# Edge MLP of a graph network: one root and one affine instruction a unit, and index lists staged by SP's transfers

**Profile.** The page is one execution under the profiler, slowest core; times in us unless marked ns, Lnnn a source line. Parts: engine busy times, 40 slices in busy tenths (PEclk is TensorE's granted clock), DMA queues, the critical chain, the costliest instruction groups (busy, mean ns, idle before and its releaser), DMA issues. The chain is left out here.

```text
span 13164.7 us, 249756 instructions
## 1 busy us (share of the span) xinstructions
PE 7438.5 (57%) x53283; PEld 6638.2 (50%) x53485; DVE 6467.4 (49%) x18807; ACT 5700.8 (43%) x20909; POOL 8045.2 (61%) x8159
## 2 busy tenths in 40 slices
PE   5787777854444444444445985555552486444443
PEld 4666666644444444443335874444441386333343
DVE  6788787875555452222224883333334775222222
ACT  4777777753333330000004985555552375222222
POOL 4666676657777776777774006777773002777776
PEclk8999999976666666666667996777765798666666
DMA  2222222222222222222223223333338363222212
GB/s 68 59 61 60 58 61 59 60 60 77 78 77 78 76 75 58 52 52 51 52 52 62 75 72 102 104 102 103 101 103 67 93 167 97 52 52 52 52 52 57
DMA packets 911960, 950.69 MB, mean 72 GB/s; under 512 B 389311, under 2 KB 650396, under 8 KB 911772
## 3 DMA queue, kind: packets, MB, share of 16 engines
q0 software_dynamic: 260160, 534.29, 15.2%
q1 hardware_dynamic: 651740, 415.73, 13.0%
HBM read 813.62 MB, written 135.81 MB: 72 GB/s over the span
## 5 line engine op out<-in xcount | busy, mean ns | idle before, releaser
L656 POOL DMA_INDIRECT sum_sage_rows<-tabH,sum_sage_index_stage x3232 | 3059.2, 947 | 1172.0 <-issue 1005.3
L449 PE MATMUL sum_sage_acc<-sum_sage_rows,sum_sage_onehot 128*128 128x130 f32 (+1 forms) x8000 | 1725.1, 405 | 2097.6 <-DMA sum_sage_rows<-tabH,sum_sage_index_stage 2066.6
L449 PEld LDWEIGHTS sum_sage_acc<-sum_sage_rows,sum_sage_onehot 128*128 128x128 f32 x8000 | 1617.9, 310 | 2181.6 <-issue 2173.9
L1043 POOL DMA_INDIRECT mlp_ga<-tabA,mlp_index_stage x1616 | 1794.2, 1110 | 848.0 <-issue 478.5
L656 POOL DMA_INDIRECT sum_gcn_rows<-tabX,sum_gcn_index_stage x1616 | 1536.0, 951 | 1222.7 <-SPq L640 704.5
L414 DVE SCALAR_TENSOR_TENSOR sum_sage_onehot<-kept_dstF,kept_tile_base,sum_sage_iota_row 128x512 f32<-128x512 f32 x1000 | 734.7, 747 | 2488.3 <-PE sum_sage_acc L449 2436.8
L1823 POOL DMA_INDIRECT sorted_edges<-sort_record,sort_rank x1616 | 1575.4, 975 | 584.4 <-issue 486.8
L449 PE MATMUL sum_gcn_acc<-sum_gcn_rows_scaled,sum_gcn_onehot 128*128 128x128 f32 x4000 | 854.9, 403 | 1208.2 <-ACT sum_gcn_rows_scaled L678 1207.6
L449 PEld LDWEIGHTS sum_gcn_acc<-sum_gcn_rows_scaled,sum_gcn_onehot 128*128 128x128 f32 x4000 | 801.1, 307 | 1262.1 <-issue 1257.8
L414 DVE SCALAR_TENSOR_TENSOR sum_gcn_onehot<-kept_dstF,kept_tile_base,sum_gcn_iota_row 128x512 f32<-128x512 f32 x500 | 369.5, 747 | 1623.3 <-PE sum_gcn_acc L449 1621.4
L678 ACT ACTIVATE sum_gcn_rows_scaled<-sum_gcn_rows,kept_one_w 128x128 f32<-128x128 f32 x1616 | 494.1, 388 | 1500.9 <-DMA sum_gcn_rows<-tabX,sum_gcn_index_stage 1500.9
(11 more groups left out here) (409 smaller groups left out, 16763.8 us busy)
## 6 DMA issues: line engine op xcount, KB each, us to landing
sum_attention_values<-sorted_edges SPq DMA_DIRECT2D x101, 1024.0 KB
mlp_target_rows<-dst_row SPq DMA_DIRECT2D x202, 256.0 KB
sum_sage_source_rows<-src_row SPq DMA_DIRECT2D x202, 256.0 KB
sum_sage_rows<-tabH,sum_sage_index_stage POOLq DMA_INDIRECT x3232
query_sums_target_rows<-dst_row SPq DMA_DIRECT2D x202, 256.0 KB
sort_target_rows<-dst_row SPq DMA_DIRECT2D x202, 256.0 KB
sort_low_rows<-src_low_row SPq DMA_DIRECT2D x202, 256.0 KB
mlp_ga<-tabA,mlp_index_stage POOLq DMA_INDIRECT x1616
```

The costliest lines, as they stand in the source:

```text
L449: pe.matmul(self.acc[:, bank, 0:self.width], self.onehot[:, j, :], row(j), start=j == 0, stop=j == S - 1).then_inc(self.product_done, 1)
L656: pool.indirect_dma_start(data[:, q, j, 0:C], None, source, bass.IndirectOffsetOnAxis(ap=stage[:, q, j:j + 1], axis=0),).then_inc(landed[q ...
L1043: pool.indirect_dma_start(ga[:, p, j, :], None, tabA, bass.IndirectOffsetOnAxis(ap=stage[:, p, j:j + 1], axis=0),).then_inc(landed[p], 16)
```

**Timings so far.**

| what | value |
| --- | --- |
| time, median of 3 runs | 13155.57 us (13146.71 to 13156.12) |
| the profiled execution's own time, and its span | 13166.32 us, 13164.7 us |
| TensorE's mean granted clock over the span | 0.741 of full speed |
| 1100 to 2000 us, inside the edge MLP: busy of PE / DVE / ACT / POOL | 704.03 / 713.60 / 650.00 / 607.90 us of 900 |
| the same stretch: granted clock of TensorE, DMA share | 0.95, 0.22 |
| 3500 to 4000 us, in the stage behind: busy of PE / DVE / ACT / POOL | 242.63 / 263.01 / 195.62 / 372.04 us of 500 |

**Task.**

```python
h = jnp.maximum(_layernorm(x, axis=-1), 0.0)
source, target = (edge_index[0], edge_index[1])
ef = jnp.concatenate([x[source], x[target]], axis=1)      # x is h here
h = jax.nn.leaky_relu(layer_norm(ef @ w1 + b1, g1, be1), SLOPE)
h = jax.nn.leaky_relu(layer_norm(h @ w2 + b2, g2, be2), SLOPE)
h = h * edge_attr[:, None]
out = jax.ops.segment_sum(h, target, num_segments=N)
```

**Change tried.** SP now brings each unit's index list into `stage` with a DMA of its own, issued ahead of the unit's target rows, and ScalarE no longer copies it. Per layer, the root is taken once a unit, over both halves, behind the squares of the second half. The affine step is one instruction over both halves, so it waits for both turned halves, and the leaky step of either half waits for it.

```diff
--- before.py
+++ after.py
@@ -995,7 +995,7 @@
         m = Mem(nc, ctx, "mlp")
         ga = m.sb("ga", [P, 2, S, C])
         stage = m.sb("index_stage", [P, 2, S], I32)
-        staged, waited = m.sem("staged"), m.sem("waited")
+        staged, waited, indexed = [m.sem(f"staged{p}") for p in range(2)], m.sem("waited"), m.sem("indexed")
         y = m.sb("y", [P, 2, G, C])
         vT = m.sb("vT", [P, 2, G, P])
         zT = m.sb("zT", [P, 2, G, P])
@@ -1037,7 +1037,7 @@
                 pool.memset(z.SUM[:], 0.0).then_inc(cleared, 1)
 
                 def gathers(u, p):
-                    pool.wait_ge(staged, u + 1)
+                    pool.wait_ge(staged[p], parity_count(u, p))
                     pool.sem_inc(waited, 1)
                     for j in range(S):
                         pool.indirect_dma_start(ga[:, p, j, :], None, tabA,
@@ -1053,7 +1053,17 @@
                 sp.dma_start(rowsb[:, 0, :], g2.partition_broadcast(P)).then_inc(w_in, 16)
                 sp.dma_start(rowsb[:, 1, :], be2.partition_broadcast(P)).then_inc(w_in, 16)
                 sp.dma_start(rowsb[:, 2, :], b2.partition_broadcast(P)).then_inc(w_in, 16)
-                pairs(z, sp, lambda u, p: lookup.sync(sp, u, p, u_ready, 2), NS)
+
+                def indices(u, p):
+                    if not peeled(u):
+                        sp.wait_ge(u_ready, u * 2 - 2)
+                        sp.sem_inc(indexed, 1)
+                    sp.dma_start(stage[:, p, :], z.srcI[:, bass.ds(u * S, S)]).then_inc(staged[p], 16)
+
+                def lists(u, p):
+                    indices(u, p)
+                    lookup.sync(sp, u, p, u_ready, 2)
+                pairs(z, sp, lists, NS)
 
             @block.vector
             def _(dve):
@@ -1079,7 +1089,7 @@
                 dve.memset(ones16[:], 1.0).then_inc(w_ready, 1)
 
                 def normal1(u, p):
-                    dve.wait_ge(std1, u * 2 + 2)
+                    dve.wait_ge(std1, u + 1)
                     dve.reciprocal(rstd[:, :, 0, :], std[:, :, 0, :]).then_inc(r1, 1)
                     dve.wait_ge(r1, u + 1)
                     for q in range(2):
@@ -1091,14 +1101,14 @@
 
                 def leaky1(u, p, q):
                     g = u * 2 + q
-                    dve.wait_ge(v_ready, g + 1)
+                    dve.wait_ge(v_ready, u + 1)
                     if not opening(u):
                         dve.wait_ge(h_ready, g - 1)
                     dve.scalar_tensor_tensor(out=zT[:, q, :, :], in0=vT[:, q, :, :], scalar=SLOPE, in1=vT[:, q, :, :],
                                              op0=ALU.mult, op1=ALU.max).then_inc(z_ready, 1)
 
                 def normal2(u, p):
-                    dve.wait_ge(std2, u * 2 + 2)
+                    dve.wait_ge(std2, u + 1)
                     dve.reciprocal(rstd[:, :, 1, :], std[:, :, 1, :]).then_inc(r2, 1)
                     dve.wait_ge(r2, u + 1)
                     for q in range(2):
@@ -1127,21 +1137,19 @@
 
             @block.scalar
             def _(act):
-                def indices(u, p):
-                    if not peeled(u):
-                        act.wait_ge(u_ready, u * 2 - 2)
-                    act.activation(stage[:, p, :], z.srcI[:, bass.ds(u * S, S)], ACT.Copy).then_inc(staged, 1)
-
                 def root(u, q, layer, squares, var_sem, std_sem, used):
-                    g = u * 2 + q
+                    if q == 1 or not opening(u):
+                        act.wait_ge(var_sem, u * 2 + q)
                     for j in range(G):
                         ins = act.activation(junk[:, layer, j, :], squares[:, q, j, :], ACT.Square,
                                              accum_out=var[:, q, layer, j:j + 1])
                     ins.then_inc(var_sem, 1)
-                    act.wait_ge(var_sem, g + 1)
+                    if q == 0:
+                        return
+                    act.wait_ge(var_sem, u * 2 + 2)
                     if not opening(u):
                         act.wait_ge(used, u)
-                    act.activation(std[:, q, layer, :], var[:, q, layer, :], ACT.Sqrt, bias=z.eps[:], scale=1.0 / C
+                    act.activation(std[:, :, layer, :], var[:, :, layer, :], ACT.Sqrt, bias=z.eps[:], scale=1.0 / C
                                    ).then_inc(std_sem, 1)
 
                 def root1(u, p, q):
@@ -1153,13 +1161,11 @@
                     root(u, q, 1, psH, var2, std2, r2)
 
                 def affine1(u, p):
-                    for q in range(2):
-                        g = u * 2 + q
-                        act.wait_ge(t_ready, g + 1)
-                        if not opening(u):
-                            act.wait_ge(z_ready, g - 1)
-                        act.activation(vT[:, q, :, :], psT[:, q, :].rearrange("p (j e) -> p j e", j=G), ACT.Identity,
-                                       bias=cols[:, 1:2], scale=cols[:, 0:1]).then_inc(v_ready, 1)
+                    act.wait_ge(t_ready, u * 2 + 2)
+                    if not opening(u):
+                        act.wait_ge(z_ready, u * 2)
+                    act.activation(vT[:].rearrange("p q j e -> p (q j e)"), psT[:].rearrange("p q e -> p (q e)"),
+                                   ACT.Identity, bias=cols[:, 1:2], scale=cols[:, 0:1]).then_inc(v_ready, 1)
 
                 def weigh(u, p):
                     if not peeled(u):
@@ -1174,10 +1180,8 @@
                         act.sem_inc(weighted_ready, 1)
 
                 act.wait_ge(w_in, 6 * 16)
-                indices(0, 0)
-                indices(1, 1)
                 skewed(act, NS, (affine1, 1), (lambda u, p: root1(u, p, 0), 0), (lambda u, p: root2(u, p, 0), 1),
-                       (lambda u, p: root1(u, p, 1), 0), (lambda u, p: root2(u, p, 1), 1), (indices, -2), (weigh, 2))
+                       (lambda u, p: root1(u, p, 1), 0), (lambda u, p: root2(u, p, 1), 1), (weigh, 2))
 
             @block.tensor
             def _(pe):
@@ -1186,7 +1190,7 @@
                         g = u * 2 + q
                         pe.wait_ge(y_ready, g + 1)
                         if not opening(u):
-                            pe.wait_ge(v_ready, g - 1)
+                            pe.wait_ge(v_ready, u)
                         for j in range(G):
                             ins = pe.transpose(psT[:, q, j * P:(j + 1) * P], y[:, q, j, :], z.ident[:])
                         ins.then_inc(t_ready, 1)
```

**Effect.** The kernel now needs 1.1% less time.

The kernel after takes 13018.89 us (median of 3 runs, 12993.3 to 13025.9) against 13155.57 us before: ratio 0.9893, 95% interval 0.9871 to 0.9916, so 137 us less. The profiled execution spans 13017.2 us (13164.7 us before).

What follows compares the result with a forecast made beforehand. The prediction took the edge MLP to be bound by a ring, no engine full, with GpSimd's gathers waiting for late-staged indices. 13155 - 120 - 35 + 20 gave 13020 us, range 12880 to 13120.

Steps and rivals of the forecast that it cites:

- three terms: Edge MLP: 120 us saved by earlier gathers, 35 us by less ScalarE work, 20 us given back by the merged affine.
- Staging the indices earlier lets the gathers start earlier: Edge MLP, GpSimd's gathers: indices no longer wait behind ScalarE's four roots, 120 us saved.
- SP's lists land 2 to 4 us sooner: Edge MLP staging: SP's transfer starts when the buffer is free and lands 2 to 4 us before ScalarE's copy would.
- part of TensorE's wait for gathered rows would remain: Edge MLP: gathers at 11.3 us stay slower than VectorE's single-visit unit of about 10.6 us, so some waiting stays.
- a ceiling of 240 us: Edge MLP: the most that late gathers cost, TensorE's 126 us wait over 202 units plus slower work; about half returns.
- A late gather costs nearly twice its wait: Edge MLP, TensorE: four matmuls took 3.75 us behind an idle 2.79 us, 1.88 us otherwise; up to about 240 us.
- One root and one affine pass a unit take work off ScalarE: Edge MLP: near 1 us less a unit, paying only where VectorE waits for roots, some 50 units times 0.7 us, 35 us.
- The leaky step of the first half waits for the whole affine pass: Edge MLP: leaky starts up to 0.6 us later in perhaps 50 units, 20 us lost.
- The strongest way to the slower side: Edge MLP: SP's 32-byte pieces queue and land later than the copy, plus 120 us affine delay: 13250 us; slower 0.07.

**Why the time came out as forecast, and which steps were wrong.**

The main cause: the index list of a unit was staged too late. ScalarE copied it behind four roots, 5.7 us after TensorE's closing matmul had freed the buffer, so GpSimd started its eight gathers late, TensorE waited for their rows (109.4 us between 300 and 2600 us of the span), and everything behind it, VectorE's wait for the roots above all (95.8 us), came late as well. With the lists brought by SP's transfers and nothing else changed the kernel took 13026.61 us, 130 us less than before; moving ScalarE's own copy ahead of three roots, with no instruction removed, took 13032.59 us, 124 us less. Moving the same copy 3.2 us back took 13446.45 us, 305 us more. The whole change gives 137 us.

The forecast was 13020 us and the time 13018.89 us. The mechanism was right, but that the sum came within 2 us is luck: two of its three terms were wrong in size, two steps behind the size of the first failed, and the errors offset each other.

- **Staging the indices earlier lets the gathers start earlier, 120 us.** The mechanism held, and the total nearly: 130 us with SP's transfers alone. The forecast that SP's lists land 2 to 4 us sooner held as well: a gather that waited for its list starts 2.9 us after the closing matmul in the kernel after, 6.7 us before (medians, 300 to 2600 us).
- **That part of TensorE's wait for gathered rows would remain,** because a unit's gathers take GpSimd 11.3 us and VectorE's plain unit 10.6 us. This step was wrong. The wait fell from 109.4 to 1.4 us (300 to 2600 us). GpSimd still needs (1650.8 + 460.5) / 185.5 = 11.4 us a unit, but the mean unit takes 12.4 us (2300 / 185): from one closing matmul to the next it is 15.2 us on average where the unit has two visits and 11.5 us where it has one. So the plain units of 10.6 us are not the pace of the stage. That the two buffers carry GpSimd over them fits with this, but no run tests it.
- **Why only about half of a ceiling of 240 us would come back.** The forecast took half for the wait that would remain. None remained, and the ceiling itself was too high (next point). Why the whole wait and its penalty gave 130 us and not more is not isolated by a run. The traces point at VectorE: it is busy 1941.31 of 2300 us after (84%), and 1839.81 before (80%), at 10.5 us a unit in both (1941.31 / 185 and 1839.81 / 175), and TensorE now waits 324.9 us for VectorE's onehots, 236.8 us before. But VectorE in turn waits 153.8 us for TensorE (112.0 + 41.8 us, for buffers of both kinds of onehots), 181.1 us before, so it is the busiest engine and not shown to be the only limit.
- **A late gather costs nearly twice its wait, since TensorE is slower behind it.** This was argued from one pair of spans: the four first matmuls of a unit took 3.75 us behind an idle 2.79 us and 1.88 us otherwise. By that pair the cost is 1.67 times the wait, (2.79 + 1.87) / 2.79, so 210 us for a wait of 126 us, and not 240. The direction held. These rows of the kernel before show the granted clock around that pair (stretch, length, busy of PE, PEld, DVE, ACT and POOL, clock, DMA share, GB/s), and the target products that follow the four matmuls, first without and then behind the idle time:

```profile
1500.00:1515.00 15.00, 10.77 (x80) 9.62 (x82) 13.72 (x27) 12.51 (x68) 7.04 (x7) 1.00 0.23 57
...
1520.50:1527.50 7.00, 6.74 (x22) 4.69 (x24) 5.63 (x9) 1.02 (x2) 5.61 (x5) 0.54 0.19 47
```

```profile
1509.00 1.95 PE L1202 MATMUL mlp_psU<-first_H,mlp_target_onehot 128*128 x16
...
1524.31 3.19 PE L1202 MATMUL mlp_psU<-first_H,mlp_target_onehot 128*128 x16
```

Behind the idle time the clock was 0.54, near the lower level of 1.2 GHz, and over the earlier stretch 1.00, the level of 2.4 GHz. Counting the target products too (3.19 against 1.95 us), this one late gather cost 3.1 us beyond its wait. But it was not typical. TensorE waited for gathered rows in 62 units between 300 and 2600 us, and in only 24 of them did the four matmuls take over 2.5 us; in the other 38 they took at most 1.96 us. Over the stage the busy time of one first matmul fell from 533 to 479 ns (373.3 / 700 and 354.3 / 740), 44 us for 808 of them, and that of a target product from 126 to 123 ns (439.4 / 3488 and 453.1 / 3685), 12 us for 4000. So the penalty was 56 us on a wait of 126 us, under half of it, and the ceiling some 180 us. The Trainium skill, in TensorE: Matmul & The Clock Gate, section What's actually happening, says that the throttled state is the default and activity releases it; the trace agrees, with 0.54 behind the idle time and 1.00 in the earlier stretch.

- **One root and one affine pass a unit take work off ScalarE, 35 us.** On top of SP's transfers the rest of the change brought 8 us (13026.61 to 13018.89 us), which is inside the noise; alone it brought 59 us. SP's transfers and the merged roots remove the same waits of VectorE for roots (95.8 us before, 32.8 us with SP's transfers alone, 22.4 us with the merged roots alone, 6.7 us with both), so the term should have been counted only on what the first one leaves. The wait that the merged roots removed there, 32.8 - 6.7 = 26 us, is more than the 8 us that came of it.
- **The leaky step of the first half waits for the whole affine pass, 20 us back.** With the affine pass of the kernel after split again it took 13022.06 us against 13018.89 us: no difference beyond the noise, which is some 20 to 30 us. The delay itself was seen: VectorE's wait for the affine pass rose from 17.2 to 33.7 us where the gathers were late, and it is 11.7 us in the kernel after against 6.8 us with the split. But the merged pass also brings the roots sooner (VectorE waits 6.7 us for them, 16.4 us with the split), which works the other way.

So the overestimates of the second and third terms nearly cancelled (35 - 20 forecast, 8 measured), and in the first a ceiling that was too high was halved for a wait that did not remain. The strongest way to the slower side, 13250 us with transfers that land later than the copy did, did not come: gathers start 3.8 us sooner. Its own sum does not close either: a delay of 120 us less the 35 us for roots gives 13240 us, which leaves 10 us for the late lists, while a copy only 3.2 us later cost 305 us.

**What to carry to other kernels.**

A small instruction that lets a long chain start belongs right behind the event that it waits for, not behind the engine's other work of the same step: compare in the timeline when it could have run and when it ran. Before moving it to another engine, move it within its own order; here that gave the same time within the noise. And when two parts of a change shorten the same wait, count that wait once, and ask which engine's busy time is the next floor.

**What the runs showed that was not expected.**

- The response to delay is far from a straight line. With ScalarE's copy moved ahead of three roots a waiting gather starts 2.6 us after TensorE's closing matmul, with SP's transfers alone 2.9 us, in the kernel before 6.7 us and with the copy moved further back 9.8 us (medians, 300 to 2600 us). Against the kernel before the first two took 124 and 130 us less and the last 305 us more: some 4 us sooner gave 0.6 us a unit, 3.2 us later cost 1.5 us a unit. Between 2.9 and 6.7 us no run shows where the slope changes.
- The gain lies in the units with one visit. From one closing matmul to the next they took 12.5 us on average before and 11.5 us after; units with two visits took 15.1 and 15.2 us.
- GpSimd's idle time says little by itself: it waits 189.9 us for indices in the kernel after (326.4 us before, 300 to 2600 us), and TensorE waits 1.4 us for its rows.
- ScalarE's sums of squares on `psU` became slower with the merged roots. They took 292 to 293 ns each in all four kernels that have them (the kernel after, the same with the affine pass split, and the two that keep the copy on ScalarE), and 273 to 274 ns in the kernel before, with SP's transfers alone and with the copy moved forward or back. The merged roots also brought a wait ahead of the squares; which of the two edits does it, no run separates.
